# Expert weights as a high and a low fp32r part, the keys turned in a bank of their own row, and the rounding of h shared with ScalarE

**Profiler page.** The page is one execution under the profiler, slowest core; times in us unless marked ns, Lnnn a source line. Parts: engine busy times, 40 slices in busy tenths (PEclk is TensorE's granted clock), DMA queues, the critical chain, the costliest instruction groups (busy, mean ns, idle before and its releaser), DMA issues.

```text
span 263.0 us, 3284 instructions; the slowest of 8 cores (257.6 to 263.0 us)
## 1 busy us (share of the span) xinstructions
PE 207.6 (79%) x1053; PEld 142.5 (54%) x1053; DVE 189.8 (72%) x444; ACT 109.6 (42%) x229; POOL 69.8 (27%) x80
## 2 busy tenths in 40 slices
PE   0968999799586778599998799779888308978984
PEld 0745666688465557557865687544455103543443
DVE  3798899937564843734779746779983998987991
ACT  2757765425361639247444355334203503105211
POOL 2036499535310100213356535510011000011000
PEclk9999999959779977855899799959997965999999
DMA  5995000000000000000000000000000000000001
GB/s 121 254 315 204 2 0 1 0 2 0 0 1 2 1 0 0 0 2 1 0 4 0 0 0 2 0 0 1 2 0 1 0 0 0 0 2 0 1 0 40
DMA packets 4105, 6.34 MB, mean 24 GB/s; under 512 B 542, under 2 KB 2891, under 8 KB 4088
## 3 DMA queue, kind: packets, MB, share of 16 engines
q1 hardware_dynamic: 4088, 6.13, 7.9%
HBM read 5.87 MB, written 0.26 MB: 23 GB/s over the span
## 4 chain that ended last, share of the span: by engine, by line
DVE 39%; PE 33%; issue 10%; ACT 7%; POOL 7%; DMA 1%; POOLq 0%; ACTq 0%; DVEq 0%; SPq 0%
PE bank L92 9%; PE bank L93 6%; PE bank L94 6%; POOL moe_act_lo L653 4%; PE bank L607 2%; DVE diff_value_products L1437 2%; DVE diff_products L1391 2%; PE bank L909 2%; DVE moe_gated L626 2%; DVE diff_a L1445 2%; DVE diff_scores L1398 2%; PE bank L1293 2%; DMA X<-in_x 1%; POOL fc2l L288 1%; DVE fp_hq L1082 1%
## 5 line engine op out<-in xcount | busy, mean ns | idle before, releaser
L653 POOL TENSOR_TENSOR moe_act_lo<-moe_act,moe_act_hi 128x256 fp32r<-128x256 f32 (+1 forms) x53 | 49.1, 933 | 75.2 <-ACT moe_act_hi L647 75.2
L92 PE MATMUL bank<-moe_xh,fc1h 128*128 128x256 f32 (+1 forms) x106 | 39.4, 372 | 10.4 <-DVE moe_gated L626 6.3
L1529 PE MATMUL bank<-identb 128*128 128x512 bf16 x147 | 38.2, 405 | 10.0 <-DVE diff_value_products L1437 10.0
L614 ACT ACTIVATE moe_gelu<-bank,small 128x256 f32<-128x256 f32 (+1 forms) x53 | 28.3, 534 | 39.5 <-PE bank L94 39.4
L626 DVE SCALAR_TENSOR_TENSOR moe_gated<-bank,small,moe_gelu 128x256 f32<-128x256 f32 (+1 forms) x47 | 26.4, 563 | 17.7 <-ACT moe_gelu L614 17.2
L93 PE MATMUL bank<-moe_xh,fc1l 128*128 128x256 f32 (+1 forms) x106 | 36.6, 345 | 0.0
L94 PE MATMUL bank<-moe_xl,fc1h 128*128 128x256 f32 (+1 forms) x106 | 36.5, 344 | 0.0
L92 PEld LDWEIGHTS bank<-moe_xh,fc1h 128*128 128x128 f32 x106 | 23.3, 220 | 16.8 <-issue 14.9
L636 DVE SCALAR_TENSOR_TENSOR moe_act<-moe_gated,small,bank 128x256 f32<-128x256 f32 (+1 forms) x47 | 25.8, 554 | 8.7 <-issue 6.8
L647 ACT ACTIVATE moe_act_hi<-moe_act 128x256 fp32r<-128x256 f32 (+1 forms) x53 | 24.8, 472 | 14.0 <-DVE moe_act L636 13.7
L1529 PEld LDWEIGHTS bank<-identb 128*128 128x128 bf16 x147 | 15.0, 103 | 26.9 <-DVE diff_value_products L1437 10.6
(11 more groups left out here) (239 smaller groups left out, 358.4 us busy)
## 6 DMA issues: line engine op xcount, KB each, us to landing
load_fc<-in_fc1T SPq DMA_DIRECT2D x2, 640.0 KB, 9.5
load_attn<-in_attnW SPq DMA_DIRECT2D x1, 576.0 KB, 11.7
ret_rope<-in_rope SPq DMA_DIRECT2D x1, 512.0 KB, 10.7
load_fc<-in_fc2T SPq DMA_DIRECT2D x1, 448.0 KB, 11.1
load_fc<-in_fc1T SPq DMA_DIRECT2D x1, 384.0 KB, 6.0
fp4w_gate_up<-in_wgu SPq DMA_DIRECT2D x1, 384.0 KB, 9.1
load_fc<-in_fc2T SPq DMA_DIRECT2D x1, 320.0 KB, 9.3
X<-in_x SPq DMA_DIRECT2D x2, 128.0 KB, 3.0
```

What stands on the lines that cost most here:

```text
L92: pe.matmul(out, w_hi, x_hi, start=start, stop=False, skip_group_check=skip)
L614: act.activation(self.GS[:, g % self.GATES, 0:u.w], self.g_bank(g), ACT.Gelu, bias=self.env.b1[:, u.slot, 1:2]).then_inc(self.gelu_done, 1)
L653: pool.tensor_tensor(self.AL[:, g % self.RING, 0:w], self.A[:, g % self.ACTS, 0:w], self.AH[:, g % self.RING, 0:w].bitcast(F32), ALU.subtr ...
L1529: pe.matmul(self.env.banks[bank][:, 0:4 * P].rearrange("p (k n) -> p k n", k=4), ident, ident.unsqueeze(1).to_broadcast([P, 4, P]), start= ...
```

**Timings so far.**

| | us |
|---|---|
| median of 3 runs | 262.38 (262.03 to 264.90) |
| the profiled execution | 264.74 |
| its span on the slowest core (core 6) | 263.0 |
| spans of the 8 cores | 257.6 to 263.0 |

**Computes.**

```
x = L0_attn_X                                     # (16, 256, 128)
x = x + 0.5 * L0_ffn(layernorm(x))                # 2 shared and 15 routed experts, top 3
x = x + L0_attn(layernorm(x))                     # retention, 8 heads of 16, gated group norm
x = x + 0.5 * L0_ffn(layernorm(x))                # the same experts again
x = x + 0.5 * L1_ffn(layernorm(x))                # fp4 block quantization of x, h and the weights
x = x + L1_attn(layernorm(x))                     # differential attention over heads
x = x + 0.5 * L1_ffn(layernorm(x))

# routed experts: all are computed, then weighed
comb = scatter(topk(softmax(xt @ gate_w.T), 3) / sum)        # (T, 15)
h = xt @ fc1_w[e].T + fc1_b[e];  a = gelu(h[F:]) * h[:F] * mult[e]
y = sum_e comb[:, e] * (a @ fc2_w[e].T + fc2_b[e])

# fp4, blocks of 16
scale = max(max|xb| / 6, 1e-12);  v = xb / scale
q = nearest of (0, .5, 1, 1.5, 2, 3, 4, 6) to |v|, ties down, * sign(v) * scale
out = (silu(q(x) @ q(w_gate).T) * (q(x) @ q(w_up).T)) quantized, @ q(w_down).T
```

**Change tried.**

- The combination weights are kept as a high and a low fp32r part in rows 0 to 14 and 32 to 46 of a tile of 128 rows whose other rows are zero. They are turned once in fp32; ScalarE copies both groups of rows as rounded values, and VectorE subtracts to leave the low part in rows 32 to 46 (`dve_comb`). The spreading matmul is fp32r, over 128 rows, with one column of a 0/1 tile repeated as its stationary matrix. The experts' second bias is split likewise into two parts.
- In retention the turned keys and the state go to the upper half of the row's own bank, so the turn no longer waits for the gate; the orders on TensorE, ScalarE and VectorE change.
- The scales and divisions of the fp4 weights move from the first expert pass to retention, and a few parameters to the second pass. The orders of loading change, and `sel` is not loaded any more.
- For h in fp4, ScalarE computes the size from which the grid step follows (Abs with a scale), and VectorE takes the larger of this and a constant inside its two rounding steps. For x in fp4, rows are only centred, and the root factor goes into the block scales.

```diff
--- before.py
+++ after.py
...
 EXPONENT = 0x7F800000
+ONE_BIT = 2.0 ** 22 - 4
 TIE_DOWN = 1.0 - 2.0 ** -23
...
+    def dve_centre(self, dve, c):
+        b = c % 2
+        dve.wait_ge(self.stats_step, 2 * c + 2)
+        dve.tensor_tensor(self.xn[:, b, :, :], self.env.X[:, tiles_of(c), :],
+                          self.mv[:, b, :, 0:1].to_broadcast([P, CT, P]), ALU.subtract).then_inc(self.xn_done, 1)
...
         dve.wait_ge(self.router, self.ROUTER * k + 7)
-        dve.tensor_tensor(self.CB[:, a:b, :], self.W[:, a:b, :], self.RD[:, a:b, :].to_broadcast([P, b - a, E]),
-                          ALU.mult).then_inc(self.router, 1)
-    def dve_parts(self, dve, k):
-        C3, CR, CB = self.C3, self.CR, self.CB
-        _, a, b = self.ROUTERS[k]
-        dve.wait_ge(self.router, self.ROUTER * k + 8)
-        wait(dve, self.c3_turned, k)
-        dve.tensor_copy(C3[:, a:b, 0:E], CB[:, a:b, :]).then_inc(self.router, 1)
-        dve.wait_ge(self.router, self.ROUTER * k + 9)
-        dve.tensor_tensor(CR[:, 0, a:b, :], CB[:, a:b, :], C3[:, a:b, 0:E], ALU.subtract).then_inc(self.router, 1)
-        dve.wait_ge(self.router, self.ROUTER * k + 10)
-        dve.tensor_copy(C3[:, a:b, E:2 * E], CR[:, 0, a:b, :]).then_inc(self.router, 1)
-        dve.wait_ge(self.router, self.ROUTER * k + 11)
-        dve.tensor_tensor(CR[:, 1, a:b, :], CR[:, 0, a:b, :], C3[:, a:b, E:2 * E], ALU.subtract)\
-            .then_inc(self.router, 1)
-        dve.wait_ge(self.router, self.ROUTER * k + 12)
-        dve.tensor_copy(C3[:, a:b, 2 * E:3 * E], CR[:, 1, a:b, :]).then_inc(self.c3_done, 1)
+        wait(dve, self.cb_turned, k)
+        dve.tensor_tensor(self.CB[:, a:b, :].rearrange("p t (k e) -> p t k e", k=2)[:, :, :, 0:E],
+                          self.W[:, a:b, :].unsqueeze(2).to_broadcast([P, b - a, 2, E]),
+                          self.RD[:, a:b, :].unsqueeze(2).to_broadcast([P, b - a, 2, E]), ALU.mult)\
+            .then_inc(self.cb_done, 1)
     def pe_turn_comb(self, pe, k):
         _, a, b = self.ROUTERS[k]
-        pe.wait_ge(self.c3_done, k + 1)
+        pe.wait_ge(self.cb_done, k + 1)
         for j in range(a, b):
-            ins = pe.transpose(self.c_bf(k)[0:3 * E, j * P:(j + 1) * P], self.C3[:, j, :], self.env.identb[:, :])
-        ins.then_inc(self.c3_turned, 1)
+            ins = pe.transpose(self.r_banks[k][0:PAIR, j * P:(j + 1) * P], self.CB[:, j, 0:PAIR], self.env.ident)
+        ins.then_inc(self.cb_turned, 1)
     def act_comb(self, act, k):
         _, a, b = self.ROUTERS[k]
-        act.wait_ge(self.c3_turned, k + 1)
+        act.wait_ge(self.cb_turned, k + 1)
         if k:
             act.wait_ge(self.y_step, self.first[1])
-        act.activation(self.comb3[:, a * P:b * P], self.c_bf(k)[0:3 * E, a * P:b * P], ACT.Copy)\
+        act.activation(self.comb2[0:PAIR, a * P:b * P], self.r_banks[k][0:PAIR, a * P:b * P], ACT.Copy)\
+            .then_inc(self.comb_hi, 1)
+    def dve_comb(self, dve, k):
+        _, a, b = self.ROUTERS[k]
+        low = self.comb2[32:PAIR, a * P:b * P]
+        dve.wait_ge(self.comb_hi, k + 1)
+        dve.tensor_tensor(low, self.r_banks[k][32:PAIR, a * P:b * P], low.bitcast(F32), ALU.subtract)\
             .then_inc(self.comb_done, 1)
...
+        e = u.slot - SHARED
+        pe.matmul(self.w_bank(g), self.env.picks[:, e:e + 1].to_broadcast([P, P]), self.comb2[:, u.a:u.a + u.w],
                   start=True, stop=True).then_inc(self.w_ready, 1)
...
-            pe.matmul(self.y_banks[min(k, 1)][:, a * P:b * P], self.env.fc2b3[:, i, :], self.comb3[:, a * P:b * P],
+        for i in range(2):
+            pe.matmul(self.y_banks[min(k, 1)][:, a * P:b * P], self.env.fc2b2[:, i, :], self.comb2[:, a * P:b * P],
                       start=False, stop=False, skip_group_check=True)
...
         elif b:
-            pe.wait_ge(self.state_done, 1)
...
     def pe_turn_k(self, pe, b):
         pe.wait_ge(self.roped, 2 * (b + 1))
-        pe.wait_ge(self.g_done, b + 1)
-        pe.transpose(self.v_banks[b][:, 0:P], self.QK[:, b, 1, 0:P], self.env.ident).then_inc(self.k_turned, 1)
+        pe.transpose(self.m_banks[b][:, CN:CN + P], self.QK[:, b, 1, 0:P], self.env.ident).then_inc(self.k_turned, 1)
     def act_kt(self, act, b):
         act.wait_ge(self.k_turned, b + 1)
-        act.activation(self.KT[:, b, :], self.v_banks[b][:, 0:P], ACT.Copy).then_inc(self.kt_done, 1)
+        act.activation(self.KT[:, b, :], self.m_banks[b][:, CN:CN + P], ACT.Copy).then_inc(self.kt_done, 1)
     def pe_state(self, pe, b):
         pe.wait_ge(self.kt_done, b + 1)
         pe.wait_ge(self.v_done, b + 1)
-        pe.matmul(self.v_banks[b][:, P:2 * P].rearrange("p (a k v) -> p a k v", a=4, k=2), self.KT[:, b, :],
+        pe.matmul(self.m_banks[b][:, CN + P:].rearrange("p (a k v) -> p a k v", a=4, k=2), self.KT[:, b, :],
                   self.V[:, b, 0, :, 0::3, :], start=True, stop=True)\
             .then_inc(self.state_ready, 1)
     def dve_state(self, dve, b):
         dve.wait_ge(self.state_ready, b + 1)
-        dve.tensor_tensor(self.SM[:, b, :], self.v_banks[b][:, P:2 * P], self.env.blocks[:, 0:P], ALU.mult)\
+        dve.tensor_tensor(self.SM[:, b, :], self.m_banks[b][:, CN + P:], self.env.blocks[:, 0:P], ALU.mult)\
             .then_inc(self.state_done, 1)
...
+            eng.wait_ge(self.step, self.grid_at(k, 0))
         else:
             eng.wait_ge(self.v_done, self.pools(k + 1))
     def per_block(self, a):
         return a[:, :].unsqueeze(2).to_broadcast([P, self.blocks, BLK])
-    def dve_scale(self, dve, k, src):
+    def dve_scale(self, dve, k, src, factor=None):
+        self.dve_maxima(dve, k, src)
+        self.dve_of_maxima(dve, k, factor)
+    def dve_maxima(self, dve, k, src):
         if k:
             self.wait_out(dve, k - 1)
         dve.tensor_reduce(self.am[:, :], src, AX.X, ALU.max, apply_absolute_value=True).then_inc(self.step, 1)
+    def dve_of_maxima(self, dve, k, factor=None):
         dve.wait_ge(self.step, self.at(k, 1))
-        dve.tensor_scalar(self.sc[:, :], self.am[:, :], 1.0 / 6.0, 1e-12, ALU.mult, ALU.max).then_inc(self.step, 1)
-        dve.wait_ge(self.step, self.at(k, 2))
+        am, n = self.am, 1
+        if factor is not None:
+            dve.tensor_tensor(self.by_row(self.fm), self.by_row(am), factor, ALU.mult).then_inc(self.step, 1)
+            dve.wait_ge(self.step, self.at(k, 2))
+            am, n = self.fm, 2
+        dve.tensor_scalar(self.sc[:, :], am[:, :], 1.0 / 6.0, 1e-12, ALU.mult, ALU.max).then_inc(self.step, 1)
+        dve.wait_ge(self.step, self.at(k, n + 1))
         dve.reciprocal(self.rs[:, :], self.sc[:, :]).then_inc(self.step, 1)
+        if factor is not None:
+            dve.wait_ge(self.step, self.at(k, n + 2))
+            dve.tensor_tensor(self.by_row(self.fs), self.by_row(self.rs), factor, ALU.mult).then_inc(self.step, 1)
+    def by_row(self, a):
+        return a[:, :].rearrange("p (t b) -> p t b", t=CT)
     def divide(self, eng, k, src):
         done = self.step if k in self.own else self.v_done
-        eng.wait_ge(self.step, self.at(k, 3))
-        eng.tensor_tensor(self.v[:, :, :], src, self.per_block(self.rs), ALU.mult).then_inc(done, 1)
+        eng.wait_ge(self.step, self.at(k, 5 if self.factor else 3))
+        rs = self.per_block(self.fs if self.factor else self.rs)
+        if self.rounds:
+            eng.scalar_tensor_tensor(self.v[:, :, :], src, TIE_DOWN, rs, ALU.mult, ALU.mult).then_inc(done, 1)
+        else:
+            eng.tensor_tensor(self.v[:, :, :], src, rs, ALU.mult).then_inc(done, 1)
+    def act_power(self, act, k):
+        self.wait_divided(act, k)
+        if k:
+            self.wait_out(act, k - 1)
+        act.activation(self.round[:, :, :], self.v[:, :, :], ACT.Abs, scale=ONE_BIT).then_inc(self.rounds, 1)
     def dve_power(self, dve, k):
...
     def dve_grid(self, dve, k):
+        if self.rounds:
+            dve.wait_ge(self.rounds, k + 1)
+            dve.scalar_tensor_tensor(self.sum[:, :, :], self.round[:, :, :], 1.5 * ONE_BIT, self.v[:, :, :],
+                                     ALU.max, ALU.subtract).then_inc(self.step, 1)
+            dve.wait_ge(self.step, self.grid_at(k, 1))
+            dve.scalar_tensor_tensor(self.q[:, :, :], self.round[:, :, :], 1.5 * ONE_BIT, self.sum[:, :, :],
+                                     ALU.max, ALU.subtract).then_inc(self.step, 1)
+            return
         dve.wait_ge(self.step, self.grid_at(k, 2))
...
+    def dve_gate_up_maxima(self, dve):
+        dve.wait_ge(self.fp4_in, 32)
+        self.QG.dve_maxima(dve, 0, self.gu_b)
     def dve_gate_up_scale(self, dve):
-        dve.wait_ge(self.fp4_in, 32)
-        self.QG.dve_scale(dve, 0, self.gu_b)
+        self.QG.dve_of_maxima(dve, 0)
     def dve_down_scale(self, dve):
...
             self.QX.wait_divided(dve, c - 1)
-        self.ln.dve_scale(dve, c)
+        self.ln.dve_centre(dve, c)
         dve.wait_ge(self.ln.xn_done, c + 1)
```

(135 more changed lines are left out.)

38 lines of the change are left out of this document (15 added, 23 removed).

**Outcome.** Run time went down by 5.4%.

The changed kernel takes 249.59 us (median of 4 runs, 249.32 to 249.69), against 262.48 us for the kernel before in the same series. The ratio is 0.9463, with a 95% interval of 0.9419 to 0.9508. The medians differ by 12.9 us; the prediction was 8.4 us less than before, with 249.5 us as the low end of its range. In some executions the cores of a die run slower at a lower granted clock, and the ratio leaves these out, so that it is not the ratio of the medians.

The account below looks back on a forecast made before the run. TensorE was taken to lose time to waits and a lowered clock beside VectorE's extra work. 262.4 - 3.0 (fp4 weights) - 1.5 (router) - 2.0 (retention) - 2.0 (fp4) = 253.9, so 254.0 us, range 249.5 to 259.5.

Parts of the forecast that it names:

- the expert-weight product: Product spreading the expert weights on TensorE: it keeps its columns, so the prediction gave it no gain.
- The fp4 weights out of the first pass: Loading and first expert pass: moving fp4 weight quantization into retention recovers TensorE's idle and clock loss, 4.6 us at most, 3.0 counted.
- Retention: Own half bank for the turned keys, state ahead of the masks, split behind them: 1.0 us a batch, 2.0 in all.
- The turn of the keys: Retention: it waits for the gate behind a 1.28 us table load; own half bank frees it, within the 2.0 us.
- The router: Three routers: the three-part split goes, its last subtractions being 1.21 us of the chain; 1.5 us counted over three.
- fp4: fp4 blocks: 1.3 us from power and round steps leaving VectorE, plus 0.7 us for the centring.
- the centring: fp4 blocks: replaces a two-part step of 1.02 us and no longer waits for the root; 0.7 us.
- The limit that was named for the rounding of h: fp4 blocks: ScalarE's step comes after its gate and up copies, hiding two of four savings; 1.3 us counted.
- The way to no gain that was named: Longer combination path stalls TensorE 1.5 us and drops the clock at three routers: 10.5 us, ending at 264.5; within 1% 0.10.

**Why the prediction was right in direction and too small.**

**The main cause was given nothing.** The prediction said that the expert-weight product keeps its columns, and counted 0 for it. This step failed: a product's columns do not tell its price if its rows differ from its neighbours'. A product over 45 rows between products over 128 rows starts 0.21 us after the one ahead, and the next two follow after 0.21 and 0.23 us, where neighbours of 128 rows start 0.12 us apart; a steady unit of an expert took 1.47 us, and with 128 rows it takes 1.18 us. With the changed kernel's product cut to its 47 rows of data and all else kept, the kernel took 260.71 us instead of 249.59. With zero rows added to the kernel before, still in bf16, it took 255.93 us instead of 263.75. So between 6.6 and 11.1 us of the 12.9 belong to the rows. Part of the 11.1 is the spread of the cores, of which the slowest sets the time: the median core lost 7.3 us by the 47 rows and gained 6.4 by the zero rows. As an estimate, the 47 spreading products of a core at 0.29 us each would make 13.6 us if TensorE bounded every unit; about half of it is found. The turn from bf16 to fp32r is not the cause, for bf16 over 128 rows kept the short step (0.37 us for three). The trace of before showed the gaps between starts; the mean length (0.28 us for both) hid them.

The Trainium skill, "TensorEngine Tiling (Array Packing)", Key Properties, says that "Changing tiling mode (not just tile) drains the TensorE". The longer distances on both sides of the narrow product agree with a drain; that 45 or 47 rows are run in another tiling mode was shown by no run here.

**The fp4 weights out of the first pass: mechanism right, size near.** The prediction counted 3.0 us for the 1.4 us stop of TensorE and the low clock behind it. With this work put back the kernel took 254.07 us, 4.5 us more (5.6 us by the ratios, 3.3 us on the median core), with a stop of 2.0 us and a clock of 0.82 and 0.75 in 48 to 56 us, where the changed kernel holds 1.00. But it was taken as free in retention, and there it costs 2.1 us (40.1 against 38.0 us); the first pass itself gained 3.6 us on cores that also stop near 19 us, and 1.6 us on cores that do not (the two kinds are told below). The price of the clock was read on the slowest core of the kernel before: the same stop of 1.4 us stands on all eight cores, and the clock fell behind it on five.

**Retention: 2.0 us were counted, and 0.1 us arrived in the stage.** (The stage runs from the first norm of retention to the last norm of the second expert pass; its times are medians of the eight cores.) The new orders by themselves do gain 2.2 us: with the fp4 work put back in the first pass, the stage took 38.0 us against 40.2 before the change. The moved fp4 work took it back. The orders and the move belong together: with the old orders beside that work the stage took 43.0 us, and the kernel 255.41; TensorE then waits another 1.59 us for a mask that VectorE makes behind the split of the next rows. One reason that was given did not hold. The turn of the keys was to be freed from a table load of 1.28 us; it is, but the copy of its result on ScalarE still stands behind that load. ScalarE's timeline of the changed kernel (core 5):

```profile
81.20 1.28 ACT L835 ACT_TABLE_LOAD   x1
82.49 0.38 ACT L835 ACTIVATE ret_g<-bank 128x256 f32<-128x256 f32 x1
82.77 0.27 ACT L847 ACTIVATE ret_k_turned<-bank 128x128 f32<-128x128 f32 x1
```

TensorE turns the keys at 80.53, and waits for the copy until 83.10. A wait taken from one engine was still in the program order of the next.

**The router: 1.5 us were counted, and none of it reached the kernel's time.** The prediction read 1.21 us for one subtraction in the chain as the cost of that instruction. Its twin on the same sizes takes 0.22 us; the long one ran beside a GpSimd operation. VectorE and GpSimd of the kernel before (core 5):

```profile
15.39 0.22 DVE L553 TENSOR_TENSOR moe_comb_rest<-moe_comb,moe_comb_parts 128x60 f32<-128x60 f32 x1
15.72 1.29 POOL L653 TENSOR_TENSOR moe_act_lo<-moe_act,moe_act_hi 128x512 fp32r<-128x512 f32 x1 [9.22 <-ACT moe_act_hi L647]
15.88 1.22 DVE L557 TENSOR_TENSOR moe_comb_rest<-moe_comb_rest,moe_comb_parts 128x60 f32<-128x60 f32 x1
```

It begins 0.16 us after the GpSimd operation and ends 0.09 us after it. Take it away and another VectorE instruction stands there: in the changed kernel a split of weights that took 0.95 us before takes 2.01.

```profile
16.08 1.29 POOL L648 TENSOR_TENSOR moe_act_lo<-moe_act,moe_act_hi 128x512 fp32r<-128x512 f32 x1 [9.12 <-ACT moe_act_hi L642]
16.19 2.01 DVE L273 TENSOR_TENSOR fc1l<-load_fc,fc1h 128x768 fp32r<-128x768 f32 x1
```

On core 5 the changed kernel is only 0.2 us ahead at the fifteenth GELU (48.0 against 48.2 us), but this is one of two kinds of cores, told below: four cores reach it at 44.5 to 46.1 us. There the shorter router and the new loading order do gain, and not by the rows alone, as the kernel before with zero rows reached it at 45.9 to 47.9 us, and the two cores of that kind at 44.8 us when the fp4 weights were put back. For the second router, the stretch between the norm of the second pass's first rows and that of its last was 15.05 us before (core 5: 87.17 to 102.22) and 15.05 us with the new router under the old retention (81.62 to 96.67). No run took the router back alone.

The Trainium skill, "SBUF — State Buffer", Who interferes with whom, states that a VectorE instruction with two SBUF inputs contends with a GpSimd instruction that reads SBUF, under an exclusive lock. The two pairs of rows agree: 0.22 us became 1.22, and 0.95 us became 2.01.

**fp4: 2.0 us counted, 2.3 us found in the stage.** The stage from the first fp4 norm to the end fell from 95.3 to 93.0 us. No expert product runs in it; still, the kernel before with zero rows took 94.3 us there, and the changed kernel with 47 rows 92.7. The clock differs there: in the kernel before it falls to 0.81, 0.50 and 0.83 in the 12 us from 192.6 us (core 0), and with the zero rows it stays at 1.00 at the same place of the stage. So the fp4 change is worth 1.3 to 2.6 us. One part was sized wrongly. For the centring, which was no longer to wait for the root, 0.7 us were counted; but VectorE's next instruction waits for the same root, 0.64 us where it was 0.88, and from the variance to the quantized rows of the second half it takes 4.69 us (core 5; 162.50 to 167.19) where it took 4.81 (172.25 to 177.06). The limit that was named for the rounding of h is there: ScalarE's new step (0.78 us) begins after its last copy for the second half, and VectorE waits 1.04 us for that copy. First the wait for the root, before and after, then the new step (core 5):

```profile
173.30 0.60 DVE L155 TENSOR_SCALAR fp_ln_xn<-X,fp_ln_meanvar,fp_ln_rstd 128x128 f32<-128x128 f32 x2 [0.88 <-POOL fp_ln_rstd L146]
```

```profile
163.65 0.42 DVE L1056 TENSOR_REDUCE fp_x_absmax<-fp_ln_xn 128x16 f32<-128x256 f32 x1 [0.64 <-POOL fp_ln_rstd L148]
```

```profile
171.49 0.46 ACT L1293 ACTIVATE fp_up<-bank 128x352 f32<-128x352 f32 x1
171.85 0.78 ACT L1090 ACTIVATE fp_h_round<-fp_h_v 128x704 f32<-128x704 f32 x1
171.99 0.89 DVE L1299 TENSOR_TENSOR fp_h<-fp_silu,fp_up 128x704 f32<-128x704 f32 x1 [1.04 <-ACT fp_up L1293]
```

**The way to no gain that was named did occur once, from another cause.** The prediction's rival was that the longer way of the combination weights would stall TensorE by 1.5 us and drop the clock at each of three routers. TensorE does wait for the combination, but 2.4 us in three waits where it was 1.6 (core 5), and only 0.41 us at the place where the clock falls. There it waits 1.62 us for the low part of the experts' second weights, and the clock is 0.86 and 0.71 in 18 to 26 us (core 5; window, length, busy time of PE, PEld, DVE, ACT and POOL, clock, DMA):

```profile
18.00:22.00 4.00, 1.98 (x6) 1.32 (x6) 3.90 (x7) 2.26 (x3) 2.48 (x2) 0.86 0.97 316
22.00:26.00 4.00, 4.00 (x14) 3.16 (x13) 2.20 (x5) 1.84 (x3) 1.32 (x2) 0.71 0.41 146
```

This happens on four of the eight cores, and goes with a race: whether VectorE's split of those weights starts behind a GpSimd subtraction or ahead of it. First core 5, then core 0:

```profile
17.95 1.36 POOL L648 TENSOR_TENSOR moe_act_lo<-moe_act,moe_act_hi 128x512 fp32r<-128x512 f32 x1 [0.58 <-ACT moe_act_hi L642]
18.12 1.48 DVE L295 TENSOR_TENSOR fc2l<-load_fc,fc2h 128x256 fp32r<-128x256 f32 x1
19.66 0.50 PE L94 MATMUL bank<-moe_act_hi,fc2h 128*128 128x512 f32 x1 [1.62 <-DVE fc2l L295]
```

```profile
18.09 0.41 DVE L295 TENSOR_TENSOR fc2l<-load_fc,fc2h 128x256 fp32r<-128x256 f32 x1
18.18 1.48 POOL L648 TENSOR_TENSOR moe_act_lo<-moe_act,moe_act_hi 128x512 fp32r<-128x512 f32 x1 [0.82 <-ACT moe_act_hi L642]
18.56 0.50 PE L94 MATMUL bank<-moe_act_hi,fc2h 128*128 128x512 f32 x1 [0.37 <-DVE fc2l L295]
```

The four cores with the long split start the fifteenth GELU at 47.9 to 48.0 us and end at 247.4 to 247.5 us; the other four, whose clock stays at 1.00 there, start it at 44.5 to 46.1 us and end at 245.0 to 245.5 us. The slowest core sets the kernel's time, so that about 2 us of what the change gained were not seen in it. In the four profiled kernels with the new loading order (the changed one, and the changed one with 47 rows, with the fp4 weights put back and with the old retention) the clock fell in this stretch on 16 of 32 cores, all with a split of 1.48 to 1.49 us; 15 of the other 16 have it at 0.41. No run moved the split, so its price is read from the two kinds of cores alone.

**What was counted gave less than counted.** With the product over its 47 rows of data, all counted steps were in the kernel, and it was 1.1% faster than before (0.9892, that is 2.8 us) where 8.5 us were counted; its units were also longer (1.53 us against 1.47). Too much in the counted steps so made up for part of the step that was given nothing, and that the forecast came as near as it did is luck.

What stays open: no run separated the fp4 steps from each other or the router from the rest. Taking back rows, fp4 weights and retention one at a time costs 11.1, 4.5 and 5.8 us, 21.4 in all, for a gain of 12.9. Most of the excess is the slowest core: on the median core the three cost 7.3, 3.3 and 2.1 us, 12.7 in all, for a gain of 12.3. By that the rows are more than half of the gain, from one profiled execution of each kernel.

**What to carry to other kernels.**

Price a matmul among others by the distance from start to start and not by its length, and look at whether its row count differs from its neighbours': here 83 zero rows beside 45 of data, which add nothing to the result, cut a unit from 1.47 to 1.20 us. When a small instruction looks dear in the chain, compare it with its twin at another moment; if the twin is short, the time can belong to another engine and pass to the next instruction. When work is moved into a slack stretch, the orders of that stretch have to be set anew around it: here retention with the moved work took 43.0 us in the old orders and 40.1 us in the new ones. Read a stop on all cores before pricing it: here the clock fell behind one stop on five cores of eight, and the four cores on the wrong side of one race were 2 us longer.

**What the runs showed of the hardware that was not expected.**

- A product over 45 or 47 rows between products over 128 rows lengthens the distance on both sides: 0.21, 0.21 and 0.23 us (45 rows, bf16), 0.21, 0.31 and 0.22 us (47 rows, fp32r), against 0.12 us for equal rows. With 128 rows, a turn of type alone (fp32r, bf16, fp32r) took 0.37 us for three steps, against 0.35 us without one.
- With 128 rows, the weight loads overlap the products ahead: in the changed kernel the load for the product at 51.31 starts at 51.20. In the kernel before, the load for the 45-row product started with the product itself (60.02 both), and so did that of the product behind it (60.23 both).
- A VectorE subtraction of 60 columns took 0.22 us alone and 1.22 us beside a GpSimd subtraction; one of 768 columns took 0.95 and 2.01 us; one of 256 columns took 0.41 us when it started 0.09 us ahead of the GpSimd subtraction and 1.48 us when it started 0.17 us behind it.
- Behind the same 1.4 us stop of TensorE (busy 2.6 of 4.00 us in 48 to 52 us) the granted clock fell in 48 to 60 us on five cores of the kernel before, to 0.50 in one window of the slowest, and stayed at 1.00 on cores 1, 2 and 4.
